# Attention units and expert tiles in one loop: heads paired in 64-row matmuls, the causal mask on VectorE

## What was changed

Attention units and expert tiles share a loop. Slot u holds unit u and, from slot 4 on, tile u - 4; the last 11 tiles follow with the projection among them, which is added to the result by an accumulating DMA. The two stacks of 48 rows of a head pair lie on partitions 0 to 47 and 64 to 111, and matmuls on them alternate between two banks. The mask of the maxima's scores is added by VectorE in the instruction that takes the maximum, not by a matmul on TensorE. Expert weights W1 and W2 are loaded by DMA for each tile; W3 stays in SBUF. The scores for the maxima are formed in five pieces over the slot. VectorE takes over two PSUM copies (`copy_outT`, `rows_out`) from ScalarE.

```diff
-        ORDER = "AABABABmBABoBBAAVABVAABABVBV"
+    A_SLOTS = (((1, 0, 0), (1, 1, 2 * P)), ((0, 0, 0), (2, 0, P)), ((0, 1, 0), (2, 1, P)),
+               ((3, 0, 0),), ((3, 1, 0),))
+    B_SLOTS = (((0, 0, 0),), ((0, 1, 0),), ((1, 0, 0), (3, 0, 3 * P)), ((1, 1, 0), (3, 1, 3 * P)),
+               ((2, 0, 0), (2, 1, 2 * P)))
+    V_ORDER = (0, 1, 3, 2)
+    V_SLOT = (1, 3, 3, 4)
+    ORDER = "AB2B2ABmx2B2AB1AVA3o"
+    FIRST_TILE_UNIT = 4
...
+        A_BANKS, B_BANKS = (bank[0], bank[1]), (bank[2], bank[3])
+        T_BANK, L_BANKS, XY_BANK = bank[4], (bank[5], bank[6]), bank[7]
...
 # SyncE
+            def load_w1(j, q, layer1_done=None):
+                e = expert_of(sp, j)
+                if layer1_done is not None:
+                    sp.wait_ge(l_ps[0], layer1_done)
+                sp.dma_start(w1_now[:, q].rearrange("p (k n) -> p k n", k=KC),
+                             row(W1.rearrange("e (k p) n -> e p k n", p=P), e)).then_inc(w1_in[q], 16)
...
+                if not in_head(i):
+                    j = tile_of(i, r)
+                    load_w1(j + 2, r % 2, j + 1)
+                    load_w2(j + 1, (r + 1) % 2, j + 1)
...
 # GpSimd
+            def mask(i, r, v):
+                pool.wait_ge(exp_done, NB * (4 * i + r) + 2 * V_SLOT[v] + 2)
+                pool.sem_inc(pool_on, 1)
+                diag = pt_diagonal(V_ORDER[v])
+                pool.affine_select(out=diag, in_=diag, compare_op=ALU.is_ge, fill=0.0, base=0,
+                                   pattern=[[0, 4], [1, P]], channel_multiplier=-1).then_inc(masked, 1)
...
+            def add_rows(j, r):
+                pool.wait_ge(y_ready, j + 2)
+                pool.sem_inc(pool_on, 1)
                 pool.indirect_dma_start(out=sums, out_offset=bass.IndirectOffsetOnAxis(
+                    ap=idx[:, r, :], axis=0), in_=ybuf[:, r % 2, :], in_offset=None,
                     compute_op=ALU.add).then_inc(added, 16)
+                pool.wait_ge(added, 16 * j + 16)
+                pool.sem_inc(rows_free, 1)
...
+            scatter_slots(8)
...
+                if not in_head(i):
+                    gather(tile_of(i, r) + 3, (r + 3) % 4)
+                if r % 2 == 0 and not (in_head(i) and r == 0):
+                    difference(i + (r - 2) // 4, (r - 1) % 4)
...
+                    pool.tensor_copy(v_unit[:, (r // 2 + 1) % 2, :, :, 0:VW], column(v_all, g)).then_inc(v_ready, 1)
+                for v in range(KB):
+                    mask(i, r, v)
+                    if in_head(i) and r < 3:
+                        scatter_slots(2)
...
+                if not in_head(i):
+                    add_rows(tile_of(i, r), r)
...
 # ScalarE
+            def slot(i, r):
+                if in_head(i) and r == 3:
+                    act.wait_ge(rt, RT_STEPS)
+                for g in range(NG):
+                    exponentials(i, r, g)
+                    if g == 2 and not (in_tail(i) and r == 3):
+                        copy_mT(i + (r + 1) // 4, (r + 1) % 4)
+                j = tile_of(i, r)
+                if not in_head(i):
+                    gelu(1, j, r % 2)
+                if not in_head(i) or r == 3:
+                    gelu(0, j + 1, (r + 1) % 2)
...
 # VectorE
-                dve.tensor_reduce(mx[:, r % 2, h0:h0 + heads, t], src, X, ALU.max
-                                  ).then_inc(s_read, 2 if first and n == O_AT - 1 else 1)
+            def maxima(i, r, g, s):
+                dve.wait_ge(a_ps, NB * (4 * i + r) + 2 * g + s + 1)
+                if not isinstance(i, int):
+                    dve.sem_inc(dve_on, 1)
+                for t, j, at in A_SLOTS[g]:
+                    w = P * (t + 1)
+                    ins = dve.tensor_tensor_reduce(
+                        out=masked_scores[:, s, at:at + w], in0=A_BANKS[s][:, at:at + w],
+                        in1=mask_row[:, T - w:T], scale=1.0, scalar=NEG, op0=ALU.add, op1=ALU.max,
+                        accum_out=mx[:, r % 2, 2 * s + j, t:t + 1])
+                ins.then_inc(a_read, 1)
...
-            def copy_w(l, q, e):
-                w, now, n = ((w1_sb, w1_now[q], KC * H), (w2_sb, w2_now[:, q], HC * H))[l]
-                dve.tensor_copy(now, w[:, bass.ds(e * n, n)]).then_inc(w_ready[l], 1)
...
 # TensorE
-                    pe.matmul(o, q_ring[0:MAX_AT, r, h0 + c, t * P:(t + 1) * P],
-                              k_ring[0:MAX_AT, r, (h0 + c) % 2, 0:w], start=True, stop=False)
-                    mm = pe.matmul(o[:, t * P:(t + 1) * P], identb[:, :], causal[:, :], start=False, stop=True)
+            def scores(i, r, g):
...
+                for c, (t, j, at) in enumerate(A_SLOTS[g]):
+                    w = P * (t + 1)
+                    for s in range(2):
+                        rows = slice(ROWS * s, ROWS * s + STACK)
+                        mm = pe.matmul(A_BANKS[s][:, at:at + w], q_ring[rows, r, j, t * P:(t + 1) * P],
+                                       k_ring[rows, r, j, 0:w], start=True, stop=True)
+                        if c == len(A_SLOTS[g]) - 1:
+                            mm.then_inc(a_ps, 1)
...
+            def slot(i, r):
+                j = tile_of(i, r)
+                a, bb, two = iter(range(NG)), iter(range(NG)), iter(range(HC))
                 for what in ORDER:
+                    if what == "A" and not (in_tail(i) and r >= 2):
+                        scores(i + (r + 2) // 4, (r + 2) % 4, next(a))
...
+                    if what == "2" and not in_head(i):
+                        layer2(j, r % 2, next(two), 2 * i + r // 2 - 1)
```

More of the change, by code:

```diff
@@ L222, in build @@
         xg = sb("xg", [P, 2, D], F32)
[L224 to L237, removed]
+        xT = sb("xT", [P, 2, KC, P], F32)
+        hT = [sb(f"hT{l}", [P, 2, HC, P], F32) for l in range(2)]
+        ybuf = sb("ybuf", [P, 2, D], F32)
         x_in = [sem(f"x_in{b}") for b in range(B)]
@@ L368, in unit_loop @@
+        def unit_loop(eng, slot):
+            for r in range(4):
+                slot(0, r)
+            with eng.Fori(1, LAST) as i:
                 for r in range(4):
-                    body(i, r, False)
+                    slot(i, r)
             for r in range(4):
-                body(UNITS // 4 - 1, r, True)
-        assert NT % 2 == 1
-        def tile_loop(eng, body):
-            with eng.Fori(0, NT // 2 - 1) as i:
-                body(i, (0, 1), (0, 1))
-            body(NT // 2 - 1, (0, 1), (0,))
-            body(NT // 2, (0,), ())
@@ L383, in expert_of, with in_head, in_tail, tile_of @@
-        def expert_of(eng, i, q):
-            j = 2 * i + q
+                slot(LAST, r)
+        def in_head(i):
+            return isinstance(i, int) and i == 0
+        def in_tail(i):
+            return isinstance(i, int) and i == LAST
+        def tile_of(i, r):
+            return 4 * i + (r - FIRST_TILE_UNIT)
+        TAIL_TILES = range(UNITS - FIRST_TILE_UNIT, NT)
+        def expert_of(eng, j):
             col = texp[0:1, j:j + 1] if isinstance(j, int) else texp[0:1, bass.ds(j, 1)]
@@ L504, in _ @@
+            for j in TAIL_TILES:
+                if j + 2 < NT:
+                    load_w1(j + 2, j % 2, j + 1)
+                if j + 1 < NT:
+                    load_w2(j + 1, (j + 1) % 2, j + 1)
             sp.wait_ge(added, 16 * NT)
+            sp.wait_ge(proj_added, 16 * B)
             sp.dma_start(out.rearrange("b (p t) d -> (b p) (t d)", p=P // B),
@@ new lines, in _ @@
+            unit_loop(pool, slot)
+            pr.before, pr.n = 8 * (LAST + 1) - 4, 0
+            ix.before, ix.n = 4 * (LAST + 1), 0
+            for j in TAIL_TILES:
+                r = j % 4
+                if j + 3 < NT:
+                    gather(j + 3, (j + 3) % 4)
+                if j == TAIL_TILES[0]:
+                    difference(LAST, 3)
+                if j == TAIL_TILES[1]:
+                    for b in range(B):
+                        pool.wait_ge(norms_ready, b + 1)
+                        scale_pair(pool, b, 1).then_inc(dn_ready[1], 1)
+                add_rows(j, r)
+                b = j - TAIL_TILES[5]
+                if 0 <= b < B:
+                    pool.wait_ge(proj_read, KB * (b + 1))
+                    pool.dma_start(sums[b * T:(b + 1) * T].rearrange("(t p) d -> p t d", p=P),
+                                   proj_rows[:, b * KB:(b + 1) * KB, :], accum_op=ALU.add).then_inc(proj_added, 16)
+                    pool.wait_ge(proj_added, 16 * (b + 1))
@@ new lines, in _ @@
+            unit_loop(act, slot)
+            for j in TAIL_TILES:
+                gelu(1, j, j % 2)
+                if j + 1 < NT:
+                    gelu(0, j + 1, (j + 1) % 2)
+                if j == TAIL_TILES[0]:
+                    act.wait_ge(ssq_ready, 1)
+                    act.activation(rms[:, :, :], ssq_b, ACT.Sqrt).then_inc(rms_ready, 1)
+                b = j - TAIL_TILES[2]
+                if 0 <= b < B:
+                    act.wait_ge(dT_ps, b + 1)
+                    if b >= 2:
+                        act.wait_ge(proj_ps, KB * (b - 1))
```

(185 more changed lines are left out.)

904 lines of the change are left out of this document (362 added, 542 removed).

## The program it belongs to

```python
x = L0_attn_x
xn = _layernorm(x, axis=-1)
x = x + attn(xn) + ffn(xn)

# attn, lam from four small vectors
q1, k1, q2, k2, v = split(xn @ Wqkv)          # 16 heads each
A1 = causal_softmax(q1 @ k1.T / sqrt(8)) @ v
A2 = causal_softmax(q2 @ k2.T / sqrt(8)) @ v
diff = A1 - lam * A2
diff = diff / sqrt(mean(diff * diff) + EPS) * (1.0 - LAMBDA_INIT)
attn = diff @ Wproj

# ffn
topv, topi = top_k(softmax(xn @ Wg + bg), 2)
h = gelu(xn @ W1[e] + b1[e])                  # 256 -> 512
h = gelu(h @ W2[e] + b2[e])                   # 512 -> 512
ffn = sum over the 2 chosen experts of topv * (h @ W3[e] + b3[e])   # 512 -> 256
```

## Baseline

| what | value |
|---|---|
| time, median of 3 | 742.95 us (742.13 to 743.61) |
| profiled execution: span | 742.2 us (its own time is among the 742.13 to 743.61 us) |
| TensorE matmul busy | 679.7 us (92%) |
| VectorE / ScalarE / GpSimd busy | 408.6 / 348.3 / 347.0 us |
| chain that ended last | PE 84%, DVE 7%, DMA 3% |
| moved by DMA | 62.79 MB, mean 85 GB/s |

### One profiled run, no edit

The page is one execution under the profiler, slowest core; times in us unless marked ns, Lnnn a source line. Parts: engine busy times, 40 slices in busy tenths (PEclk is TensorE's granted clock), DMA queues, the critical chain, the costliest instruction groups (busy, mean ns, idle before and its releaser), DMA issues.

```text
span 742.2 us, 18185 instructions
## 1 busy us (share of the span) xinstructions
PE 679.7 (92%) x5378; PEld 490.8 (66%) x5411; DVE 408.6 (55%) x874; ACT 348.3 (47%) x830; POOL 347.0 (47%) x554
## 2 busy tenths in 40 slices
PE   0999579999999999999986899999999999999991
PEld 0555345555555555555533799999999999999990
DVE  5676888888888888888847522332223322233210
ACT  0332257766666666666673142333333433334330
POOL 9343045555555555555566324344443444444421
PEclk9999889999999999999998999999999999999997
DMA  5469622313132313232117611212212122121124
GB/s 174 159 220 314 197 80 61 100 58 100 58 100 58 100 58 96 63 88 70 56 41 255 231 28 30 35 28 42 35 29 35 28 42 35 28 35 28 35 24 127
DMA packets 55997, 62.79 MB, mean 85 GB/s; under 512 B 7191, under 2 KB 48247, under 8 KB 55942
## 3 DMA queue, kind: packets, MB, share of 16 engines
q1 hardware_dynamic: 40662, 41.33, 17.5%
q0 software_dynamic: 8704, 10.37, 8.7%
q10 hardware_dynamic: 6608, 10.81, 4.7%
HBM read 39.84 MB, written 24.33 MB: 86 GB/s over the span
## 4 chain that ended last, share of the span: by engine, by line
PE 84%; DVE 7%; DMA 3%; issue 2%; ACT 2%; SPq 1%; POOL 0%; DVEq 0%; ACTq 0%; POOLq 0%
PE bank L1332 28%; PE bank L1224 11%; PE bank L1167 11%; PE bank L1355 10%; PE bank L1211 9%; PE bank L1169 4%; PE bank L1181 3%; PE bank L1234 2%; PE bank L1311 2%; PE bank L1243 1%; DVE mx L911 1%; PE bank L1325 1%; PE bank L1353 1%; DMA sums<-d_all,idx 1%; DVE big L882 1%
## 5 line engine op out<-in xcount | busy, mean ns | idle before, releaser
L911 DVE TENSOR_REDUCE mx<-bank 128x1 f32<-128x384 f32 (+3 forms) x352 | 207.7, 636 | 42.8 <-PE bank L1169 41.3
L805 ACT ACTIVATE shared<-bank 128x512 f32<-128x512 f32 (+1 forms) x352 | 180.2, 553 | 86.0 <-PE bank L1211 48.5
L840 ACT ACTIVATE d_all<-bank,b12T 128x128 f32<-128x128 f32 x312 | 89.1, 369 | 151.0 <-PE bank L1332 151.0
L1332 PE MATMUL bank<-d_all,x_all 128*128 128x128 f32 x1248 | 145.7, 275 | 0.1
L1332 PEld LDWEIGHTS bank<-d_all,x_all 128*128 128x128 f32 x1248 | 142.4, 192 | 0.4 <-ACT d_all L840 0.4
L1167 PE MATMUL bank<-shared,big 125*128 125x384 bf16 (+3 forms) x512 | 129.1, 303 | 9.9 <-DVE mx L911 8.1
L626 POOL TENSOR_SCALAR_AFFINE_SELECT shared<-shared 128x512 f32<-128x512 f32 x128 | 80.8, 639 | 93.7 <-ACT shared L805 92.7
L1111 DVE COPY d_all<-bank 128x256 f32<-128x256 f32 x39 | 16.6, 425 | 174.5 <-PE bank L1325 174.5
L1211 PE MATMUL bank<-big,shared 128*128 128x256 bf16 (+3 forms) x480 | 110.3, 297 | 1.4 <-ACT shared L805 0.9
L1169 PE MATMUL bank<-causal,identb 128*128 128x128 bf16 x512 | 98.7, 221 | 0.0
L1167 PEld LDWEIGHTS bank<-shared,big 125*128 125x128 bf16 x512 | 49.4, 98 | 70.3 <-DVE mx L911 60.5
(11 more groups left out here) (161 smaller groups left out, 683.7 us busy)
## 6 DMA issues: line engine op xcount, KB each, us to landing
big<-in_L_ffn_W ACTq DMA_DIRECT2D x16, 512.0 KB, 3.7
big<-q_stack SPq DMA_DIRECT2D x64, 96.0 KB, 2.2
shared<-k_stack SPq DMA_DIRECT2D x64, 96.0 KB, 2.2
shared<-in_L_ffn_W SPq DMA_DIRECT2D x8, 512.0 KB, 8.1
q_stack<-big SPq DMA_DIRECT2D x8, 384.0 KB, 3.1
k_stack<-big SPq DMA_DIRECT2D x8, 384.0 KB, 3.3
x_all<-in_L_attn_x SPq DMA_DIRECT2D x4, 512.0 KB, 9.1
q_stack<-big SPq DMA_DIRECT2D x8, 256.0 KB, 3.2
```

The lines of the kernel that those rows point to most:

```text
L805: act.activation(pt[kb][:, h0:h0 + heads, :], src, ACT.Exp, scale=SCALE).then_inc(exp_done, 2 if last and n == M_AT - 1 else 1)
L840: ins = act.activation(hT[layer][:, q, c, :], bank[2 * layer + q][:, c * P:(c + 1) * P], ACT.Gelu, bias=b12T[:, bass.ds((layer * NE + e) * ...
L911: dve.tensor_reduce(mx[:, r % 2, h0:h0 + heads, t], src, X, ALU.max).then_inc(s_read, 2 if first and n == O_AT - 1 else 1)
L1332: mm = pe.matmul(o[:, c * P:(c + 1) * P], w[:, k * H + c * P:k * H + (c + 1) * P], rows[:, k, :], start=(k == 0), stop=(k == chunks - 1))
```

## On the chip

New time over old: 1.0517, so slower.

The changed kernel takes 782.32 us (778.28 to 783.63) against 742.76 us (742.13 to 743.61): slower by 5.2%, ratio 1.0517 with a 95% interval of 1.0489 to 1.0546. The profiled execution spans 781.8 us.

A forecast was written before the change was run, and what follows sets the result against it. GpSimd's chain was to bound the shared slots: 105 us set-up, 56 head slots, 28 x 15.7 = 440, tail 85 with some 22 for the projection, and 7 contention gave 715 us, between 650 and 775.

The forecast's parts named there:

- The mechanism of the loop: Shared slots: GpSimd closes a longer loop than TensorE, about 13.9 us, about 3.6 us more in every second slot.
- The price of a slot: Slots with unit and tile: 15.7 us on average, 28 x 15.7 = 440 us.
- From the last mask to the scatter-add: GpSimd's chain in a shared slot: piece of value matmuls, layer 3 and weighted copy, an estimated 3.5 us.
- the landing of the scatter-add: GpSimd's chain in a shared slot: 2.42 us of waiting, after 0.9 us of start and 1.64 us.
- The tail: Leftover tiles after the shared slots: 11 x 7.7 = 85 us, with some 22 us for the projection.
- 7 us for contention: Whole kernel: 7 us for contention with weights that now come by DMA for each tile.
- The head: Before the shared slots: 105 us set-up, 56 us for four head slots, whose masks stand behind 32 scatters.
- The named way to the other side: Weight traffic lengthens each scatter-add's wait by 2 us or more; slot 18 us, total 780 us; slower overall 0.30.
- TensorE's saving: Attention unit: mask matmuls removed (0.9 us), half the other scores if heads overlap (2.3 us); slot about 14.3 us of TensorE.
- the maxima before: VectorE: 7 us of maxima per unit, some 11 us with the copies it takes over, below the slot's time.

## Review

### Why the prediction was wrong

Forecast was 715 us (650 to 775), faster; measured were 782.3 us against 742.8 us. The main cause of the slower time is the order of GpSimd's queue in the slots that hold an attention unit and an expert tile: the wait for a tile's scatter-add and the next gather stand ahead of the masks that the value matmuls wait for. With that wait and gather moved behind the masks and no other work touched, the kernel took 741.0 us: 41 us, all that the change had lost. A slot went from 16.6 to 14.9 us, and TensorE was then busy 97% of it.

- **The mechanism of the loop was right for every second slot.** The forecast said that GpSimd's chain would be longer than TensorE's work, and longer still in every second slot: by its own terms 13.9 us and 17.5 us. The longer slots took 18.4 us in the mean, and the value matmuls waited for the masks there. The shorter ones took 14.9 us in the mean, and there TensorE set the pace: it was busy 13.81 of 13.9 us looked at.
- **The price of a slot was too low by 0.9 us.** Forecast 15.7 us, measured 16.6 us, 25 us over 28 slots. Half of that lies in the shorter slots, which the forecast charged with GpSimd's 13.9 us, below the 14.3 us that it gave TensorE itself; most took 14.7 us. In the longer ones two terms were too small. From the last mask to the scatter-add, an estimated 3.5 us in the forecast, a slot of 16.84 us took 4.76 us, and the mean was 5.6 us. And the landing of the scatter-add, 2.4 us in the forecast, took 3.2 us in the mean and up to 4.7 us; with little weight traffic the 27 gaps between the scatter-adds of these slots lost 12.7 us. Behind the 5.6 us stands a cost that no row before shows: in 8 of the 13 longer slots TensorE, after its wait for the masks, has a lower clock for the value matmuls, which then take 3.55 to 4.49 us instead of 2.4 us, 12.6 us in all. Windows of the changed kernel (us, then busy time and instructions of the engines, PEclk, DMA share, GB/s), then its chain:

```profile
446.00:450.00 4.00, 1.24 (x11) 0.82 (x9) 1.68 (x6) 3.52 (x10) 3.26 (x8) 1.00 0.56 128
450.00:452.20 2.20, 1.48 (x8) 0.40 (x12) 0.00 (x0) 0.00 (x0) 2.20 (x5) 0.53 1.05 406
...
460.00:472.00 12.00, 12.00 (x117) 8.36 (x115) 7.03 (x29) 8.83 (x18) 3.58 (x6) 1.00 0.46 121
```

```profile
450.72 3.73 PE bank L1095 x32
...
466.73 2.29 PE bank L1095 x32
```

  After 4 us in which it was busy 1.24 us, the granted clock is 0.53, near 1.2 GHz, and the unit's values take 3.73 us; at a granted clock of 1.00 they take 2.29 us. The length of the wait alone doesn't tell which slots are slow: after 3.48 us here and 1.94 us elsewhere they were, after 3.01 and 1.82 us they were not.
- **The tail was the worst term.** Forecast were 85 + 22 us for 11 tiles and the projection, from 7.7 us a tile as before, and 7 us for contention, all of it counted here; the last 146 us of the span are tail, of which 12.4 us lie behind the start of the last scatter-add. So the step that failed by most is the pace of the tiles before, carried over to the leftover tiles. The 7.7 us came from a stage whose gathers ran ahead of the scatter-adds in pairs; in the tail each gather waits for the scatter-add before it, and the projection's accumulating DMAs stand in the same queue. Moving the waits in the tail as well gave 9.3 us (741.0 to 731.6 us), 7 us of it in the tail of the profiled executions; leaving out three of the four accumulating DMAs then gave another 10.4 us (731.6 to 721.3 us). Norms spread over the tiles gave 3.1 us, about the spread of the runs. What else the tail's excess is made of was not tried.
- **The head was mis-sized.** Forecast were 105 + 56 us to the first shared slot; measured were 93 + 78 us. The set-up was 12 us shorter, the four head slots 22 us longer than forecast. Of the 56 us, 39 were four units at the old pace of 9.8 us and 17 the scatters of token slots. The scatters were about right: with 24 of the 32 left out, the time from the first scatter to the first scatter-add fell from 95.1 to 80.2 us. The old pace was not: without these scatters a head slot still took 14 to 15 us. The trace suggests why, but no run shows it: the kernel before had hidden work by interleaving units, exponentials of a unit now start when the values of the unit before are done, and with no tile to fill in TensorE has a clock of 0.56. How that splits was not tried.
- **The named way to the other side came near in time, not in cause.** It said that weight traffic lengthens each landing by 2 us or more, a slot takes 18 us and the time is 780 us. With the loads of W1 and W2 cut to 32 KB each the kernel took 764.0 us: traffic costs 18 us, and 0.3 us a landing.
- **TensorE's saving was real.** Scores went from 129.1 to 67.5 us busy, transposed scores from 110.3 to 66.7 us, and 98.7 us of mask matmuls vanished; these overlap other work, and the whole busy time fell by 42 us. A unit and a tile took 9.8 + 7.7 us apart and 14.9 us in one slot once GpSimd's wait was out of the way, near the 14.3 us forecast. (The forecast put the maxima before at 7 us a unit on VectorE; the row gives 6.5. Nothing hung on it.)

Three errors of the same sign, 25 us in the slots, 10 in set-up and head, 32 in the tail, make the 67 us between 715 and 782.

### What to carry to other kernels

When two stages are merged into one loop, write down for each in-order queue which item of the next round stands behind a wait of this one; a queue at 40% busy can close the longest loop. Put waits for landings directly ahead of the instruction that needs them, behind all that others wait for. When two engines take turns in setting the pace, take the larger of the two slot by slot and average after that. And price the ramp and the tail of the merged loop on their own rows: the pace of a stage that was interleaved with itself doesn't carry over to its leftovers.

### What the runs showed of the hardware

- A scatter-add of 128 rows of 1 KB took GpSimd 1.6 us and then 2.25 to 4.7 us until its landing was seen; with half of the traffic gone the mean wait was still 2.55 us. The Trainium skill (DMA: Bandwidth & Descriptors, Anatomy of one DMA) gives 2.0 us fixed, set-up included, plus the bytes at 436 GB/s for a transfer issued by GpSimd, an estimate of 2.3 us for these 128 KB; the time from the instruction's start to its landing, 3.7 us and up, is longer, and only the shortest waits behind the instruction, 2.25 us in the tail and 2.4 us in the slots, come near it.
- The granted clock of TensorE fell to 0.53 after 4 us with 1.24 us of work, in the middle of a loop where it was busy 91% on the whole, and stood at 0.56 in the head. In 8 of 13 slots where TensorE had waited 1.85 to 4.09 us for the masks, 32 value matmuls took 3.55 to 4.49 us; in the other slots they took about 2.4 us.
- Two heads on separate rows overlapped in TensorE: 512 matmuls of the scores took 67.5 us of busy time at a mean of 324 ns, against 129.1 us at 303 ns before.
- Adding the mask in the instruction that takes the maximum costs VectorE little: 224.9 us in 512 instructions against 207.7 us in 352 without it.
